# Value products between the two score products of a head pair, in a cross-attention and expert kernel

**Trace summary.** The page is one execution under the profiler, slowest core; times in us unless marked ns, Lnnn a source line. Parts: engine busy times, 40 slices in busy tenths (PEclk is TensorE's granted clock), DMA queues, the critical chain, the costliest instruction groups (busy, mean ns, idle before and its releaser), DMA issues.

```text
span 384.7 us, 9043 instructions
## 1 busy us (share of the span) xinstructions
PE 318.7 (83%) x2466; PEld 180.5 (47%) x2482; DVE 327.0 (85%) x720; ACT 294.4 (77%) x710; POOL 184.8 (48%) x537
## 2 busy tenths in 40 slices
PE   0955699779799989988899999998998998885953
PEld 0542244335455555545455555555555554444632
DVE  5877999998979999999989899999899998883641
ACT  1389698987978888888888888888989889883221
POOL 6320448874434545454545454545454544442322
PEclk9965555657978999999989898999899999897997
DMA  7981566645686686767875757676868788963000
GB/s 243 346 327 30 109 133 102 136 89 100 137 124 128 115 139 141 137 141 139 153 136 123 147 114 147 125 146 132 141 134 137 146 136 124 150 131 68 20 23 27
DMA packets 155746, 50.72 MB, mean 132 GB/s; under 512 B 146429, under 2 KB 153085, under 8 KB 155710
## 3 DMA queue, kind: packets, MB, share of 16 engines
q1 hardware_dynamic: 152990, 43.22, 59.6%
q10 hardware_dynamic: 2720, 7.08, 5.1%
HBM read 12.33 MB, written 2.10 MB: 38 GB/s over the span
## 4 chain that ended last, share of the span: by engine, by line
DVE 25%; PE 25%; ACT 17%; issue 16%; POOL 8%; DMA 6%; SPq 2%; POOLq 1%; DVEq 0%; ACTq 0%
DVE s_max L898 14%; ACT probs L560 12%; PE scores L1355 5%; DMA probsT<-probs 5%; POOL nb L696 3%; PE back L1445 3%; PE ffn L1433 3%; PE front L1329 3%; POOL nb L692 2%; PE scores L1316 2%; PE ffn L1478 2%; PE heads_out L1373 2%; POOL w_raw L765 2%; ACT maskT L504 1%; PE back L1447 1%
## 5 line engine op out<-in xcount | busy, mean ns | idle before, releaser
L560 ACT ACTIVATE probs<-scores,nb,q_scale 128x512 uint8<-128x512 f32 x256 | 196.8, 778 | 42.7 <-POOL nb L696 42.3
L898 DVE TENSOR_REDUCE s_max<-scores 128x2 f32<-128x1024 f32 x128 | 155.2, 1214 | 18.4 <-PE scores L1355 17.6
L1355 PE MATMUL scores<-kT,qT 48*128 48x512 bf16 x256 | 86.7, 433 | 23.2 <-ACT probs L560 19.1
L692 POOL TENSOR_TENSOR nb<-s_max,q_nscale 128x2 f32<-128x2 f32 x128 | 31.0, 242 | 132.8 <-DVE s_max L898 122.2
L1355 PEld LDWEIGHTS scores<-kT,qT 48*128 48x128 bf16 x256 | 20.4, 94 | 81.4 <-ACT probs L560 57.8
L1433 PE MATMUL ffn<-gu_w,am 128*128 128x512 bf16 x210 | 55.1, 383 | 1.1 <-issue 0.4
L1373 PEld LDWEIGHTS heads_out<-V,probsT 128*128 128x128 f16 x1024 | 37.6, 98 | 34.8 <-issue 24.3
L560 ACT ACTIVATION_READ_ACCUMULATOR probs<-scores,nb,q_scale 128x1 f32 x256 | 51.2, 200 | 0.0
L1373 PE MATMUL heads_out<-V,probsT 128*128 128x16 f16 x1024 | 46.4, 172 | 4.2 <-DMA probsT<-probs 4.2
L696 POOL TENSOR_TENSOR nb<-nb,ln_levels 128x2 f32<-128x2 f32 x128 | 39.2, 307 | 10.0
L1478 PE MATMUL ffn<-dn_w,hm 128*128 128x256 bf16 x256 | 39.2, 305 | 3.0 <-DVE hm L1153 3.0
(11 more groups left out here) (168 smaller groups left out, 515.3 us busy)
## 6 DMA issues: line engine op xcount, KB each, us to landing
w_raw<-in_w_experts ACTq DMA_DIRECT2D x8, 768.0 KB, 10.4
x_ln<-in_x SPq DMA_DIRECT2D x16, 128.0 KB, 2.4
x_res<-in_x SPq DMA_DIRECT2D x16, 128.0 KB, 2.4
probsT<-probs SPq DMA_TRANSPOSE x128, 3.1
out_x<-y SPq DMA_DIRECT2D x16, 128.0 KB, 1.8
ctxT<-in_ctx_t ACTq DMA_DIRECT2D x1, 512.0 KB, 5.7
wkv_sb<-in_wkv SPq DMA_DIRECT2D x1, 512.0 KB, 7.2
bias_row<-in_biases SPq DMA_DIRECT2D x1, 260.0 KB
```

What stands on the lines that cost most here:

```text
L560: nc.scalar.activation(low[:, j, :, 0], scores[i][:, j, :], ACT.Exp, bias=nb[:, i, j:j + 1], scale=q_scale[:, parity(t), hd:hd + 1], accum ...
L692: nc.gpsimd.tensor_tensor(nb0[:, i, :], s_max[:, i, :], q_nscale[:, parity(t), 2 * pair:2 * pair + 2], ALU.mult) \
L898: nc.vector.tensor_reduce(s_max[:, pair % 2, :], scores[pair % 2][:, :, :], axis=AX.X, op=ALU.max) \
L1355: last = nc.tensor.matmul(scores[pair % 2][:, j, :], qT[r, parity(t), pair, :], kT[r, pair, :], start=True, stop=True)
```

**Old kernel.**

- time, median of 3 runs: 383.78 us (383.06 to 386.17)
- time of the profiled execution, its span: 386.52 us, 384.7 us
- granted TensorE clock, mean: 0.866
- busy: PE, PEld: 318.7 us (83%), 180.5 us (47%)
- busy: DVE, ACT, POOL: 327.0 us (85%), 294.4 us (77%), 184.8 us (48%)
- chain that ended last: DVE 25%, PE 25%, ACT 17%, issue 16%, POOL 8%, DMA 6%

**Task.**

```python
q, k, v = ...                      # layernorm(x) @ Wq, ctx @ Wkv, split in 16 heads, rounded to 8 bits
attn = jnp.einsum('bhqd,bhkd->bhqk', q, k)
attn = jax.nn.softmax(attn.astype(jnp.float32), axis=-1)
attn = _fq_unsigned(attn, axis=-1)                 # rounded to 0..255 of the row's largest
x = x + jnp.einsum('bhqk,bhkd->bhqd', attn, v) @ Wp + bp      # heads joined
for e in range(E):                                 # ternary weights, 8-bit activations
    y = bitlinear(jnp.square(jax.nn.relu(g)) * u, wd[e])
    out = out + jnp.where((idx == e)[:, None], y, 0.0)
```

**Change tried.** The scores of a pair are issued head by head. In seven of the eight slots the eight value products stand between the two; in slot 2 the turn of the attention rows stands there, and the values follow the second head. The waits and the counts of the semaphores stay as they were.

```diff
-            def score(t, pair):
+            def score_head(t, pair, j):
 
                 t, pair = unit(t, pair)
                 if not exists(t):
                     return
-                if pair == 0:
+                if pair == 0 and j == 0:
                     after(pe, qT_done, t)
                 before, b_pair = unit(t, pair - 2)
+                after(pe, exp_done, before, 2 * b_pair + j + 1)
+                r = slice(j * SLOT, j * SLOT + ROWS)
+                ins = nc.tensor.matmul(scores[pair % 2][:, j, :], qT[r, parity(t), pair, :],
+                                       kT[r, pair, :], start=True, stop=True)
+                if j == 1:
+                    ins.then_inc(scores_done.sem, 1)
+
+            def score(t, pair):
+
                 for j in range(2):
-                    after(pe, exp_done, before, 2 * b_pair + j + 1)
-                    r = slice(j * SLOT, j * SLOT + ROWS)
-                    last = nc.tensor.matmul(scores[pair % 2][:, j, :], qT[r, parity(t), pair, :],
-                                            kT[r, pair, :], start=True, stop=True)
-                last.then_inc(scores_done.sem, 1)
+                    score_head(t, pair, j)
...
                 for u in range(PAIRS):
-                    score(t, u + 2)
+                    score_head(t, u + 2, 0)
                     if u == 2:
                         if exists(back1):
                             turn_attention(back1)
+                    else:
+                        values(t, u - LAG)
+                    score_head(t, u + 2, 1)
+                    if u == 2:
+                        values(t, u - LAG)
                     if u == 6:
                         if exists(ffn1):
                             gate_up(ffn1, 3)
-                    values(t, u - LAG)
```

**Effect.** Slower: a run takes 9.5% more time than it did.

The changed kernel is 9.5% slower: ratio to the kernel before 1.095, 95% interval 1.0853 to 1.1047. Ratios here compare the fast runs of two kernels, medians are of all their runs, so the two differ somewhat.

The account below looks back on a forecast made before the run. The prediction took a ring of waits through scores, maxima, bias and exponentials, with no engine full, as the bound; 1.0 us net a tile, some 60% absorbed, left 0.4 us over 16 tiles, +6.4 us: 390.2 us, range 381 to 398.

Parts of the forecast that it names:

- a ring of waits: Second score product, maxima, bias, exponentials, then the score product two pairs on; claimed to bound the kernel where the change acts.
- lateness of the second head: With values between the heads, the second product starts about 0.54 us after the first, moving the maxima by some 0.5 us.
- 1.0 us of delay in a tile: Net per tile: about four losing slots cost 1.4 us, two of three that waited give 0.4 us back.
- 60% of it be absorbed: VectorE's other work and later waits should absorb some 60% of the tile's net delay, leaving 0.4 us over 16 tiles.
- The pair that runs side by side: Where TensorE comes late, both heads' products run together on different array rows: two took 0.39 us.
- Slot 2: The maxima there began only at 203.59, so the turn ahead of them was claimed to cost nothing.
- The way to the other side: If slots with waiting second heads dominate the chain, half of 10.6 us saved gives 378.5 us; over 1% faster: chance 0.20.

**Why the prediction was wrong.**

Forecast were 390.2 us, range 381 to 398, and slower by over 1% as the likeliest. The direction came out; the size did not: 423.88 us, a loss of 39 us against 6.

**The main cause of the outcome is that score products on 48 rows stand alone between full-height ones: a slot holds TensorE for 0.93 us instead of 0.54 us, and TensorE's granted clock falls from about 0.87 to 0.81.** With the same order and score products over all 128 rows the kernel took 384.59 us. With zero columns streamed on top, so that the slot took 0.92 us and the second head came even later, it took 388.42 us. Both kept the clock above 0.90. With its TensorE 83% busy the kernel before bore a clock of 0.87, and with its clock at 0.94 or more the kernel with zero columns bore the longer slot; the changed kernel had both the longer slot and the lower clock.

How the 39 us divide between TensorE time and clock is an estimate, made in two ways that lie close together. At nearly equal clock the change costs 0.9 to 1.2 us a tile: 19.79 us against 18.9 us at full clock, 20.91 us at 0.92 against 19.7 us, the mean of four tiles, at 0.91. That is 15 to 19 us in 16 tiles. With one value product between the heads, a slot of 0.94 us, the kernel took 405.5 us at a clock of 0.860, and the kernel before 383.2 to 388.1 us at 0.862 to 0.866, 17 to 22 us less. So 15 to 22 us are the price at the clock of before, and the other 17 to 24 us go with the fall of the clock, about half of the loss each. Five runs of the changed kernel, time and mean granted clock, fit this:

```
us      clock
418.17  0.827
423.34  0.813
423.88  0.809
427.05  0.807
442.27  0.756
```

The time spent at half clock is twice (1 - clock) of the span, 144 us in the first and 215 us in the last, and between them 71 us more at half clock went with 24 us more time, 0.34 us for each. The median run spent 161 us there, the kernel before about 100 us; 61 us at 0.34 each are 21 us. This price is a slope through runs of one kernel, no experiment by itself, and another kernel has another: in the kernel before, 388.14 us at 0.854 and 381.39 us at 0.897 give 0.20. The 35 us between the changed kernel and the one with zero columns are not the clock's share of the loss either, since that one ran at 0.94 to 0.96, above the kernel before.

**The step that failed.** The prediction said that where the change acts no engine is full and a ring of waits bounds the kernel, so it priced the parted pair as lateness of the second head alone. TensorE's time and clock were not in the sum. The runs showed TensorE's share of the chain that ended last go from 25% to 56% (53% with one value product between the heads, in a run of 409.26 us), 15 to 22 us of TensorE time at equal clock, and 17 to 24 us with the clock. Over ten steady tiles the clock was 0.96 before and 0.79 in the run that was profiled after, and a tile at 0.71 took 24.88 us.

The sum had 1.0 us of delay in a tile and let 60% of it be absorbed, which no row had shown. That a tile at full clock was longer by 0.9 us is no support for the 1.0 us: it is another cost. Even undiminished, 1.0 us in 16 tiles would have given 400.9 us. That the direction came out right owes something to luck: the mechanism that gave it is a small part of the loss, as the next point shows.

**The later second head.** The prediction held that the maxima need both heads, and that values ahead of the second delay them by up to 0.5 us. The second head did come late, 0.61 us behind the first at full clock, but that is little of the cost. With the same order, score products over all rows and zero columns it came 0.71 us behind the first, and the kernel took 388.42 us, at a clock of 0.94 to 0.96. Without the zero columns, at 0.90 to 0.93, it took 384.59 us, ratio 1.0006, with steady tiles 0.2 us longer than those of before at full clock. With the values ahead of both heads it took 389.96 us.

**The pair that runs side by side.** This was in the prediction and is right: two ready products took 0.39 us together, and parted each holds TensorE for 0.32 us. It was priced only as lateness of the second head. The trace shows 0.39 us of TensorE time lost in each slot, the loss of running side by side and two more changes between a score product and a full-height one. With only one of the eight value products between, all of that is paid (the slot took 0.94 us), and the kernel took 410.98 us; with 0.39 us of full-height zero products added in each slot of the kernel before, and no head parted, it took 386.95 us, though TensorE was busy for 99% of the steady part. TensorE time by itself was thus cheap while the clock stayed up, 19.2 us a tile against 18.9 us. It stops being cheap at a low clock: a tile of the changed kernel took 19.79 us at full clock and 24.88 us at 0.71, and in its longest run VectorE waited 70.1 us for scores instead of 17.6 us.

**Slot 2.** The forecast that the turn of the attention rows between the heads costs nothing held: that part alone took 386.50 us, ratio 1.0000.

**The way to the other side**, that values fill the wait for the exponential and free time behind them, didn't show: TensorE's waits for exponentials ahead of score products came to 19.1 us in the whole kernel before, and fell to 6.7 us, while the time went the other way. The 378.5 us that the prediction gave this way lay outside its own range of 381 to 398 us.

**The clock gate.** In both kernels the clock falls to half behind a short wait of TensorE, for the turned rows of the second norm, but not behind every wait: the kernel before stayed at full clock from 126 to 183 us, with waits of up to 0.51 us in that stretch. Before, it was back after some 3 us; after, one fall lasted some 16 us, with PE busy throughout; with score products over all rows and zero columns the wait of 0.68 us at the same place brought no fall. The Trainium skill, "TensorE: Matmul & The Clock Gate", Part 1, says that the array's clock is halved when it has been idle and given back when it has been busy. The trace agrees with the first half in both kernels: the fall comes behind a wait. With the second half it agrees in the kernels with full-row score products, and not in the changed one by PE's busy row, in which the pauses behind lone score products count as busy, and which stood full for 16 us at half clock.

What stays open is which of two things keeps the clock low: the 48 rows of a lone product, or the pauses around it. Both went away in the kernels with full rows, and no run parts them. It is open too why one value product between the heads left the clock higher (0.81 to 0.86) than eight did (0.76 to 0.83), with the same time on TensorE in a slot.

**What to carry to other kernels.**

Two short-row products on different rows of the array are one unit: put nothing between them, not even one small product, since most of the cost is paid with it (25 of 39 us with one eighth of the values). Before pricing a reordering on TensorE, ask what it does to the granted clock, and read tiles at equal clock apart from tiles at low clock; in this kernel, 83% busy on TensorE, the lower clock took about as much as the added TensorE time did. To see what an order costs by itself, replace the pauses with streamed zero columns of equal time, and read the clock beside the time: here the zero columns raised the clock above that of the kernel before, so the time that came back was more than the clock had taken.

**What the runs showed of the hardware.**

- More work on TensorE raised its clock. 512 added products of zeros took the mean from 0.87 (kernel before, 0.854 to 0.897 over 25 runs) to 0.911 to 0.937 (10 runs), and 0.39 us more in each of 128 slots cost 1% of the time.
- A score product on 48 rows holds up a following full-height product until 0.32 us after its start, alone or as a pair, at full clock; over 128 rows the next one starts after 0.22 us.
- PE's busy row can stand at 100% for 16 us while the clock is at its lower level (0.50 from 236 to 252 us in the changed kernel's trace).
